# Embedding steps of a language-model tower in another order, with the table gathers issued earlier

## The chip, the cores and the metric

One core of one Trainium2 chip. The metric is the device time of one execution in microseconds (us). TensorE does the matrix products, VectorE (DVE in the rows) and ScalarE (ACT) the elementwise work, GpSimd (POOL) small arithmetic and the indirect gathers and scatters, SyncE (SP) issues plain DMA transfers. Each engine works through its own list of instructions in order and waits on semaphores.

## The reference

Token ids of 128 sequences by 128 positions go through one tower: an embedding by three-tap convolution, a gated attention unit, a second attention with a mixture of experts behind it. The change lies in the first two.

```
# embedding: one row of a table of 8000 x (3 taps x 128) per token
h[t] = table[id[t-1], tap 0] + table[id[t], tap 1] + table[id[t+1], tap 2]
# gated attention unit on hn = layernorm(h), then normed = layernorm(hn)*g + b
v, gate = split(silu(normed @ Wh + bh))
Z   = silu(normed @ Wqk + bqk)
q,k = Z * gamma + beta
A   = square(relu(q @ k.T / 128))
h   = h + (A @ v * gate) @ Wo + bo + hn
# then attention with 8 heads, a mixture of 64 experts (top 2), residuals
```

All arithmetic is in 32-bit floats.

## The kernel before

The kernel has three blocks one after the other: a front block (embedding stage, and the second attention with the routing of tokens), the experts, and a last block that puts the experts' rows back. The change is in the embedding stage, some 390 us at the start.

The stage works on 32 groups of 4 sequences (128 x 512 numbers) in a software pipeline. Every engine runs `body(i)` for i from 0 to 36; in it `on(l)` is true where group i-l exists, so in one step i the engines work on several groups at once: gathers for group i, sums and statistics for i-1, normalisation for i-2, products, gates and q, k for i-3, the attention square for i-4, the gated output for i-5. Instructions of one step are issued in the order in which they are written.

- GpSimd, `body(i)`: small statistics of group i-2 (L195 to L207, among them a power, L200, and behind a wait for VectorE's `mv_done`), then four indirect gathers of group i (L212) into one of three buffers `emb`.
- SyncE: for each group a wait for its gathers and for the sums of two groups before, then four shift transfers of the outer taps by one position (L170, L171, from `emb` into `prev` and `next_`, two buffers each), then two writes of zeros to a table used later (L174).
- VectorE, in order: nt (L343, out of PSUM), the two gated products vg (L349), the two sums of the three taps (L356, L358), statistics (L363, L366), q and k (L371), the rectification r (L377), the bias add to the residual (L380), the output add (L386), the two value adds (L391).
- ScalarE, in order: z (L293), first gate (L296), the square of r (L300), second gate (L303), normalisation n (L308, four pieces), v (L315, two pieces), residual copies (L319, four pieces).
- TensorE, in order: transposes (L233), attention times values (L243), z and first gate (L249, L250), q times k (L257), second gate (L261), output (L268), values (L276, whose second half writes into the bank that the second gate is read from).

The second attention begins its own steps in the last four steps of this stage (`in_turn`), and its later constants wait for the end of the embedding.

Of the kernel before, what the change touches and what calls it, by code (L numbers as in the profile page):

```python
# [18 lines left out]
ALU = mybir.AluOpType  # L19
ACT = mybir.ActivationFunctionType  # L20
AX = mybir.AxisListType.X

P = 128
VOCAB = 8000
TAPS = 3
SEQS = 128
G = 4
GROUPS = SEQS // G
# [20 lines left out]
def after(eng, sem, value):  # L49

    if not isinstance(value, int) or value > 0:
        eng.wait_ge(sem, value)  # L52
# [40 lines left out]


def embedding(nc, s, ins, ctx, held):


    stage = Shared()

    def sb(name, shape, dt=F32):  # L100
        return ctx.enter_context(nc.sbuf_tensor("a_" + name, shape, dt))
# [4 lines left out]
    def sem(name):  # L106
        return held.enter_context(nc.semaphore("a_" + name))

    ids = sb("ids", [P, SEQS], I32)
    emb = [sb(f"emb{i}", [P, G, TAPS * P]) for i in range(3)]  # L110
    prev, next_ = two("prev", [P, G, P]), two("next", [P, G, P])
    wh = sb("wh", [P, 512])
    wqk = sb("wqk", [P, P])
# [4 lines left out]
    h0 = two("h0_", [P, G, P])  # L118
    bn = sb("bn", [P, G, 6])
    mv = two("mv", [P, G, 2])  # L120
# [12 lines left out]
    b_n, b_x, b_y, b_s, b_vt0, b_vt1, b_o = bank  # L133

    loaded, edges, zero_made, zeroed = sem("loaded"), sem("edges"), sem("zero_made"), sem("zeroed")
    emb_in = [sem(f"emb_in{i}") for i in range(3)]
    shifted = [sem(f"shifted{i}") for i in range(2)]
    half_done, h0_done, bn_done, mv_done = sem("half"), sem("h0"), sem("bn"), sem("mv")
    ve_done, pow_done, rs_done, hu_done, hb_done = sem("ve"), sem("pow"), sem("rs"), sem("hu"), sem("hb")
# [14 lines left out]
    def sync(sp):  # L154
        def first_loads():
            for dst, src in ((ids[:], ins["ids"]), (wqk[:], ins["Wqk"]), (wh[:], ins["Wh"]),
                             (wo[:], ins["Wo"].rearrange("(c p) n -> p c n", p=P)),
                             (bv[:], ins["bh"][:, 0:2 * P].to_broadcast([P, 2 * P])),
                             (bo[:], ins["bo"].to_broadcast([P, P]))):
                sp.dma_start(dst, src).then_inc(loaded, 16)  # L160

        def body():
            sp.wait_ge(edges, 4)
            sp.wait_ge(zero_made, 2)

            for i in range(GROUPS):
                sp.wait_ge(emb_in[i % 3], 16 * G * (i // 3 + 1))
                after(sp, h0_done, i - 1)
                for lo, hi in ((0, CUT), (CUT, P - 1)):
                    sp.dma_start(prev[i % 2][lo + 1:hi + 1], emb[i % 3][lo:hi, :, 0:P]).then_inc(shifted[i % 2], 16)  # L170
                    sp.dma_start(next_[i % 2][lo:hi], emb[i % 3][lo + 1:hi + 1, :, 2 * P:3 * P]).then_inc(shifted[i % 2], 16)  # L171
                for part in range(E // GROUPS):
                    at_row = (i * (E // GROUPS) + part) * P
                    sp.dma_start(ins["slot_parts"][at_row:at_row + P], zrow[:]).then_inc(zeroed, 16)  # L174
            sp.wait_ge(zeroed, 16 * E)
        return first_loads, body

    def gpsimd(pool):
        for b in range(2):
            nc.gpsimd.memset(prev[b][:], 0.0).then_inc(edges, 1)  # L180
            nc.gpsimd.memset(next_[b][:], 0.0).then_inc(edges, 1)
        pool.wait_ge(loaded, 16 * LOADS)

        def body(i):
            def on(l):
                return 0 <= i - l < GROUPS

            if on(2):
                m, b = i - 2, i % 2

                pool.wait_ge(mv_done, G * m + G)
                after(pool, n_done, m - 1)
                after(pool, hu_done, m - 1)
                after(pool, rs_done, 2 * m)
                nc.gpsimd.tensor_scalar(ve[:, 0, :], mv[b][:, :, 1], EPS, None, ALU.add).then_inc(ve_done, 1)  # L195
                nc.gpsimd.tensor_scalar(ve[:, 1, :], mv[b][:, :, 1], 1.0 + EPS, EPS * EPS,
                                        ALU.mult, ALU.add).then_inc(ve_done, 1)
                nc.gpsimd.tensor_scalar(nm[:], mv[b][:, :, 0], -1.0, None, ALU.mult).then_inc(ve_done, 1)
                pool.wait_ge(ve_done, 3 * m + 3)
                nc.gpsimd.tensor_tensor(rs[b][:, RS0:RS1 + 1, :].rearrange("p a t -> p (a t)"),  # L200
                                        ve[:].rearrange("p a t -> p (a t)"), s.expo[:],
                                        ALU.pow).then_inc(pow_done, 1)
                pool.wait_ge(pow_done, m + 1)
                nc.gpsimd.tensor_tensor(rs[b][:, MR0:MR1 + 1, :], rs[b][:, RS0:RS1 + 1, :],
                                        nm[:].rearrange("p (a t) -> p a t", a=1).to_broadcast([P, 2, G]),
                                        ALU.mult).then_inc(rs_done, 1)
                nc.gpsimd.tensor_scalar(rs[b][:, ONE_RS0, :], rs[b][:, RS0, :], 1.0, None, ALU.add).then_inc(rs_done, 1)  # L207
            if on(0):

                after(pool, h0_done, i - 2)  # L210
                for t in range(G):
                    nc.gpsimd.indirect_dma_start(  # L212
                        emb[i % 3][:, t, :], None, ins["table"],
                        bass.IndirectOffsetOnAxis(ap=ids[:, i * G + t:i * G + t + 1], axis=0),
                        bounds_check=VOCAB - 1, oob_is_err=False).then_inc(emb_in[i % 3], 16)

        return body

# [63 lines left out]
    def scalar(act):  # L282
        def body(i):
            def on(l):
                return 0 <= i - l < GROUPS
# [4 lines left out]
            if on(3):  # L290
                act.wait_ge(z_ps, g + 1)
                after(act, qk_done, 2 * (g - 1))
                nc.scalar.activation(z[b][:], b_x[:], ACT.Silu, bias=s.vec[:, C_BQK:C_BQK + 1]).then_inc(z_done, 1)  # L293
                after(act, vg_done, 2 * (g - 2))
                act.wait_ge(g_ps, 2 * g + 1)
                nc.scalar.activation(gate[g % 3][:, 0, :], b_y[:], ACT.Silu, bias=s.vec[:, C_BG0:C_BG0 + 1]).then_inc(g_done, 1)  # L296
            if on(4):
                act.wait_ge(r_done, w + 1)
                after(act, vt_ps, 2 * w)
                nc.scalar.activation(at[:], r[:], ACT.Square).then_inc(at_done, 1)  # L300
            if on(3):
                act.wait_ge(g_ps, 2 * g + 2)
                nc.scalar.activation(gate[g % 3][:, 1, :], b_x[:], ACT.Silu, bias=s.vec[:, C_BG1:C_BG1 + 1]).then_inc(g_done, 1)  # L303
            if on(2):
                act.wait_ge(rs_done, 2 * m + 2)
                after(act, nt_ps, m - 1)
# [18 lines left out]
    def vector(dve):  # L325
# [6 lines left out]
        def body(i):  # L332
            def on(l):
                return 0 <= i - l < GROUPS
# [10 lines left out]
            if on(5):  # L345
                after(dve, o_ps, x)
                for ch, bk in enumerate((b_vt0, b_vt1)):
                    dve.wait_ge(vt_ps, 2 * x + 1 + ch)
                    V.tensor_tensor(vg[:, ch, :], bk[:], gate[x % 3][:, ch, :], ALU.mult).then_inc(vg_done, 1)  # L349
            if on(1):  # L350

                dve.wait_ge(emb_in[k1 % 3], 16 * G * (k1 // 3 + 1))
                dve.wait_ge(shifted[a], SHIFTS * 16 * (k1 // 2 + 1))
                after(dve, n_done, k1 - 1)
                after(dve, hu_done, k1 - 1)
                V.tensor_tensor(h0[a][:], prev[a][:], emb[k1 % 3][:, :, P:2 * P], ALU.add).then_inc(half_done, 1)  # L356
                dve.wait_ge(half_done, k1 + 1)
                V.tensor_tensor(h0[a][:], h0[a][:], next_[a][:], ALU.add).then_inc(h0_done, 1)  # L358
                dve.wait_ge(h0_done, k1 + 1)
                after(dve, mv_done, G * k1)  # L360
                after(dve, rs_done, 2 * (k1 - 1))
                for t in range(G):
                    V.bn_stats(bn[:, t, :], h0[a][:, t, :]).then_inc(bn_done, 1)  # L363
                for t in range(G):
                    dve.wait_ge(bn_done, G * k1 + t + 1)
                    V.bn_aggr(mv[a][:, t, :], bn[:, t, :]).then_inc(mv_done, 1)  # L366
            if on(3):
                dve.wait_ge(z_done, g + 1)
                after(dve, sim_ps, g - 1)
# [3 lines left out]
            if on(4):  # L373

                dve.wait_ge(sim_ps, w + 1)
                after(dve, at_done, w)
                V.tensor_scalar(r[:], b_s[:], 0.0, 1.0 / P, ALU.max, ALU.mult).then_inc(r_done, 1)  # L377
            if on(3):
                dve.wait_ge(hu_done, g + 1)
                V.tensor_tensor(seqs(g), seqs(g), bo[:].rearrange("p (t n) -> p t n", t=1).to_broadcast([P, G, P]),  # L380
                                ALU.add).then_inc(hb_done, 1)
            if on(5):

                dve.wait_ge(o_ps, x + 1)
                dve.wait_ge(hb_done, x + 1)
                V.tensor_tensor(seqs(x), b_o[:].rearrange("p (t n) -> p t n", t=G), seqs(x), ALU.add).then_inc(h1_done, 1)  # L386
# [1139 lines left out]
```

## Time and profile before

| | |
|---|---|
| median of three runs | 1506.55 us (1504.38 to 1506.81) |
| the profiled execution, its own time | 1504.35 us |
| its span from first to last instruction | 1502.5 us |
| mean granted TensorE clock | 0.931 of full speed |
| embedding stage | from the start to some 400 us |
| first sum L356 of group 0, group 31 | 24.09 us, 362.19 us |

In rows of a timeline the columns are start and length in us, engine, line, operation, written tile <- read tiles, and the number of instructions merged in the row; in brackets stands how long the engine idled before the row, and what ended that. L343 is line 343 of the kernel before. In rows of waits, the instruction that waited stands left of the arrow and what it waited for on the right, then the total, the number of times and the longest.

### The profile page before, as it was taken

What the parts mean: (1) busy time and instruction counts of PE and PEld (TensorE: products, weight loads), DVE (VectorE), ACT (ScalarE), POOL (GpSimd) and SP (SyncE); (2) the same over time, 40 slices, a digit from 0 to 9 for tenths busy, and PEclk for the clock granted to TensorE, in tenths of its full rate; (3) what the DMA queues carried; (4) which work ended last, traced back from release to release, by engine and by line L of the source; (5) the groups of instructions that cost most, each with busy time, mean ns of one, the idle gap of its engine ahead of it and who ended that gap; (6) DMA issues with size and microseconds to landing.
All of it is one profiled execution on the core that took longest, in us unless ns stands there. A gap on an engine that the chain in (4) does not pass through costs nothing. (4 is left out here: it accounts for less than half of the span.)

```text
span 1502.5 us, 36087 instructions
## 1 busy us (share of the span) xinstructions
PE 1172.9 (78%) x11349; PEld 927.5 (62%) x11350; DVE 908.3 (60%) x2612; ACT 857.5 (57%) x1738; POOL 912.6 (61%) x1188
## 2 busy tenths in 40 slices
PE   1799889889879989888888888824798988988600
PEld 0466667667657777667666666622677777777500
DVE  2588777778656888888788887840222222222177
ACT  1556556566578887777777777511234434334355
POOL 5777677665233888888788888783344444344433
PEclk9899999999989999999999999956799999999855
DMA  5676766764100112111111111101435464335299
GB/s 175 215 232 218 230 200 211 228 205 158 60 6 29 60 57 79 52 50 43 41 39 37 37 38 39 43 31 30 156 130 179 130 206 140 118 106 184 76 343 327
DMA packets 112474, 185.56 MB, mean 123 GB/s; under 512 B 17287, under 2 KB 80310, under 8 KB 110256
## 3 DMA queue, kind: packets, MB, share of 16 engines
q1 hardware_dynamic: 87952, 134.75, 26.7%
q0 software_dynamic: 24352, 48.72, 10.3%
q8 instruction: 84, 1.38, 0.4%
q14 instruction: 86, 0.70, 0.2%
HBM read 92.00 MB, written 87.88 MB: 120 GB/s over the span
## 5 line engine op out<-in xcount | busy, mean ns | idle before, releaser
L645 POOL DMA_INDIRECT slots<-b_rows,b_sidx x256 | 258.6, 1010 | 75.5 <-issue 73.7
L1377 POOL DMA_INDIRECT back<-c_yl,c_dl x101 | 98.2, 972 | 158.8 <-DVE c_yl L1339 134.1
L1305 ACT ACTIVATE c_ht<-c_ph,c_b 128x128 f32<-128x128 f32 x256 | 73.0, 368 | 170.4 <-PE c_ph L1261 170.4
L212 POOL DMA_INDIRECT a_emb<-in_table,a_ids x128 | 139.8, 1092 | 45.7 <-issue 39.1
L984 DVE TENSOR_REDUCE b_mxp<-b_s 128x16 f32<-128x2048 f32 x64 | 146.7, 2293 | 20.7 <-PE b_s L684 19.4
L856 ACT ACTIVATE b_et<-b_s 128x2048 f32<-128x2048 f32 x64 | 119.2, 1862 | 3.8 <-PE b_s L699 3.8
L1297 ACT ACTIVATE c_htl<-c_ph,c_b 128x384 f32<-128x384 f32 (+2 forms) x132 | 75.8, 587 | 56.6 <-PE c_ph L1235 53.5
L1235 PE MATMUL c_ph<-c_xtl,w 128*128 128x384 f32 (+2 forms) x264 | 92.5, 501 | 14.6 <-DVE c_xtl L1330 13.7
L1377 POOL DMA_INDIRECT back<-c_y,c_d x64 | 62.1, 971 | 66.1 <-DVE c_y L1353 50.5
L699 PE MATMUL b_s<-b_qa,b_kp 32*128 32x128 f32 x2048 | 75.1, 283 | 29.3 <-DVE b_mxp L984 27.6
L902 ACT ACTIVATE b_kp<-b_x,b_side 128x512 f32<-128x512 f32 x64 | 46.3, 773 | 81.1 <-PE b_x L800 81.1
L699 PEld LDWEIGHTS b_s<-b_qa,b_kp 32*128 32x128 f32 x2048 | 62.9, 186 | 47.2 <-DVE b_mxp L984 47.0
L684 PE MATMUL b_s<-b_kp,b_q 32*128 32x256 f32 x1024 | 74.3, 404 | 18.2 <-ACT b_et L856 18.1
L1261 PE MATMUL c_ph<-c_xt,w 128*128 128x128 f32 x512 | 74.8, 292 | 16.3 <-issue 13.0
L276 PE MATMUL a_bank<-a_wh,a_nt 128*128 128x256 f32 x256 | 68.8, 398 | 23.0 <-ACT a_gate L303 23.0
L1348 DVE TENSOR_SCALAR c_xt<-c_px,vec 128x128 f32<-128x128 f32 x64 | 26.2, 409 | 96.6 <-PE c_px L1267 96.6
L1261 PEld LDWEIGHTS c_ph<-c_xt,w 128*128 128x128 f32 x512 | 66.3, 202 | 20.7 <-issue 17.3
L1235 PEld LDWEIGHTS c_ph<-c_xtl,w 128*128 128x128 f32 x264 | 46.1, 190 | 52.9 <-DVE c_xtl L1330 19.7
L1272 PE MATMUL c_py<-w,c_ht 128*128 128x128 f32 x512 | 72.9, 288 | 2.3 <-issue 2.3
L300 ACT ACTIVATE a_at<-a_r 128x512 f32<-128x512 f32 x32 | 20.2, 630 | 92.3 <-DVE a_r L377 92.3
L268 PEld LDWEIGHTS a_bank<-a_wo,a_vg 128*128 128x128 f32 x512 | 62.0, 192 | 15.9 <-issue 14.3
L200 POOL TENSOR_TENSOR a_rs<-a_ve,expo 128x8 f32<-128x8 f32 x32 | 69.7, 2178 | 2.7
(171 smaller groups left out, 3229.1 us busy)
## 6 DMA issues: line engine op xcount, KB each, us to landing
w<-in_w SPq DMA_DIRECT2D x64, 576.0 KB
slots<-a_zrow SPq DMA_DIRECT2D x64, 528.0 KB, 4.3
back<-b_zeros SPq DMA_DIRECT2D x16, 1024.0 KB, 3.9
d_got<-back SPq DMA_DIRECT2D x32, 512.0 KB, 5.7
out<-d_res POOLq DMA_DIRECT2D x32, 256.0 KB, 5.5
a_prev<-a_emb SPq DMA_DIRECT2D x32, 224.0 KB
a_next<-a_emb SPq DMA_DIRECT2D x32, 224.0 KB
c_x<-slots SPq DMA_DIRECT2D x64, 66.0 KB, 3.8
```

Source lines behind the costliest of these rows:

```text
L212: nc.gpsimd.indirect_dma_start(emb[i % 3][:, t, :], None, ins["table"], bass.IndirectOffsetOnAxis(ap=ids[:, i * G + t:i * G + t + 1], axis=0),
L645: nc_g.indirect_dma_start(ins["slots"], bass.IndirectOffsetOnAxis(ap=sidx[:, 2 * (z * G + t) + kk:2 * (z * G + t) + kk + 1], axis=0), rows ...
L684: last = nc.tensor.matmul(p_s[:, pair_cols(r4, half)], q[c][lane4, t * P:(t + 1) * P], kp[c][lane4, :, t * P:(t + 1) * P], start=True, sto ...
L699: last = nc.tensor.matmul(p_s[:, at:at + P], kp[buf][lane4, eo, t * P:(t + 1) * P], qa[h][lane4, 2 * half + eo, :], start=True, stop=True)
L856: nc.scalar.activation(et[h][:].rearrange("p a k n -> p (a k n)"), p_s[:], ACT.Exp).then_inc(ex_done, 1)
L984: V.tensor_reduce(mxp[:, 16:16 + 4 * P].rearrange("p (k r z) -> p r k z", k=4, z=32)[:, :, :, 0], p_s[:].rearrange("p (r k j) -> p r k j", ...
L1235: nc.tensor.matmul(p_h[ch][:, 0:n * P], w12[b1_][:, ch * P:(ch + 1) * P], xtl[:, first * P:(first + n) * P], start=True, stop=True).then_i ...
L1261: last = nc.tensor.matmul(p_h[b1_ % 2][:, ch * P:(ch + 1) * P], w12[b1_][:, ch * P:(ch + 1) * P], xt0[:], start=True, stop=True)
L1272: last = nc.tensor.matmul(p_y[:, 0:P], ht0[b2_ % 2][:, ch, :], w12[b2_][:, FF + ch * P:FF + (ch + 1) * P], start=(ch == 0), stop=(ch == FC ...
L1297: nc.scalar.activation(htl[:, ch, first * P:(first + n) * P], p_h[ch][:, 0:n * P], ACT.Gelu_apprx_tanh, bias=b1[:, bass.ds(e * FC + ch, 1) ...
L1305: nc.scalar.activation(ht0[b % 2][:, ch, :], p_h[b % 2][:, ch * P:(ch + 1) * P], ACT.Gelu_apprx_tanh, bias=b1[:, bass.ds(e * FC + ch, 1)]) ...
L1377: nc.gpsimd.indirect_dma_start(ins["back"], bass.IndirectOffsetOnAxis(ap=index, axis=0), rows, None, bounds_check=2 * TOKENS - 1, oob_is_e ...
```

## The change

Three things change, all in the embedding stage. GpSimd issues the gathers of group i+1 in step i (those of groups 0 and 1 both in step 0), and there are four `emb` buffers with a semaphore each. ScalarE's square comes behind the second gate. On VectorE the order becomes: nt, gated products, q and k, r, the two sums, the bias add, the statistics, the output add, the value adds. The arithmetic is the same.

```diff
 def embedding(nc, s, ins, ctx, held):
+    AHEAD = 4
...
-    emb = [sb(f"emb{i}", [P, G, TAPS * P]) for i in range(3)]
+    emb = [sb(f"emb{i}", [P, G, TAPS * P]) for i in range(AHEAD)]
...
-    emb_in = [sem(f"emb_in{i}") for i in range(3)]
+    emb_in = [sem(f"emb_in{i}") for i in range(AHEAD)]
...
-                sp.wait_ge(emb_in[i % 3], 16 * G * (i // 3 + 1))
+                sp.wait_ge(emb_in[i % AHEAD], 16 * G * (i // AHEAD + 1))
                 after(sp, h0_done, i - 1)
...
-            if on(0):
-
-                after(pool, h0_done, i - 2)
-                for t in range(G):
-                    nc.gpsimd.indirect_dma_start(
-                        emb[i % 3][:, t, :], None, ins["table"],
...
+            for e in (0, 1) if i == 0 else (i + 1,):
+                if e < GROUPS:
+                    after(pool, h0_done, e - AHEAD + 1)
+                    for t in range(G):
+                        nc.gpsimd.indirect_dma_start(
+                            emb[e % AHEAD][:, t, :], None, ins["table"],
...
+            if on(3):
+                act.wait_ge(g_ps, 2 * g + 2)
+                nc.scalar.activation(gate[g % 3][:, 1, :], b_x[:], ACT.Silu, bias=s.vec[:, C_BG1:C_BG1 + 1]).then_inc(g_done, 1)
             if on(4):
                 act.wait_ge(r_done, w + 1)
                 after(act, vt_ps, 2 * w)
                 nc.scalar.activation(at[:], r[:], ACT.Square).then_inc(at_done, 1)
-            if on(3):
-                act.wait_ge(g_ps, 2 * g + 2)
-                nc.scalar.activation(gate[g % 3][:, 1, :], b_x[:], ACT.Silu, bias=s.vec[:, C_BG1:C_BG1 + 1]).then_inc(g_done, 1)
...
+            if on(3):
+                dve.wait_ge(z_done, g + 1)
+                after(dve, sim_ps, g - 1)
+                for dst, ga, be in ((q, C_GA0, C_BE0), (k, C_GA1, C_BE1)):
...
+            if on(4):
+
+                dve.wait_ge(sim_ps, w + 1)
+                after(dve, at_done, w)
+                V.tensor_scalar(r[:], b_s[:], 0.0, 1.0 / P, ALU.max, ALU.mult).then_inc(r_done, 1)
             if on(1):
...
                 dve.wait_ge(shifted[a], SHIFTS * 16 * (k1 // 2 + 1))
...
                 V.tensor_tensor(h0[a][:], h0[a][:], next_[a][:], ALU.add).then_inc(h0_done, 1)
+            if on(3):
+                dve.wait_ge(hu_done, g + 1)
+                V.tensor_tensor(seqs(g), seqs(g), bo[:].rearrange("p (t n) -> p t n", t=1).to_broadcast([P, G, P]),
+                                ALU.add).then_inc(hb_done, 1)
+            if on(1):
                 dve.wait_ge(h0_done, k1 + 1)
...
                     V.bn_aggr(mv[a][:, t, :], bn[:, t, :]).then_inc(mv_done, 1)
-            if on(3):
-                dve.wait_ge(z_done, g + 1)
...
-            if on(4):
...
-            if on(3):
-                dve.wait_ge(hu_done, g + 1)
...
```

SyncE's list changes only in the buffer and semaphore that it names (`i % AHEAD`).

## Rows read from the trace of the kernel before

**Rows 1.** Stretch, its us; PE, PEld, DVE, ACT, POOL busy; clock, DMA share, GB/s.

```profile
61.98:359.80 297.82, 267.77 (x1568) 205.53 (x1568) 235.73 (x540) 180.57 (x378) 214.73 (x270) 0.97 0.68 217
```

**Rows 2.** Timeline of VectorE: the first sum of groups 4, 5 and 31.

```profile
65.45 0.68 DVE L356 TENSOR_TENSOR a_h<-a_prev,a_emb 128x512 f32<-128x512 f32 x1
...
75.45 0.68 DVE L356 TENSOR_TENSOR a_h<-a_prev,a_emb 128x512 f32<-128x512 f32 x1
...
362.19 0.68 DVE L356 TENSOR_TENSOR a_h<-a_prev,a_emb 128x512 f32<-128x512 f32 x1
```

**Rows 3.** The waits between 60 and 350 us, over some 26 steps.

```profile
ACT a_at L300 <- DVE a_r L377: 80.0, 26, 5.3
...
DVE a_h L356 <- DMA a_next<-a_emb: 19.7, 16, 3.0
PE a_bank L276 <- ACT a_gate L303: 19.7, 16, 2.9
```

**Rows 4.** Timeline, GpSimd and VectorE: statistics, last gather, sum, statistics.

```profile
198.51 0.42 POOL L195 TENSOR_SCALAR a_ve<-a_mv 128x4 f32<-128x4 f32 x1 [1.13 <-DVE a_mv L366]
...
206.94 1.38 POOL L212 DMA_INDIRECT a_emb<-in_table,a_ids  x1 [0.30 <-issue]
...
219.23 0.69 DVE L356 TENSOR_TENSOR a_h<-a_prev,a_emb 128x512 f32<-128x512 f32 x1 [2.39 <-DMA a_next<-a_emb]
...
221.93 0.42 POOL L195 TENSOR_SCALAR a_ve<-a_mv 128x4 f32<-128x4 f32 x1 [3.05 <-DVE a_mv L366]
```

**Rows 5.** Timeline of all engines in the step from 65.45 to 75.45.

```profile
68.85 0.68 DVE L377 TENSOR_SCALAR a_r<-a_bank 128x512 f32<-128x512 f32 x1
...
69.56 0.63 ACT L300 ACTIVATE a_at<-a_r 128x512 f32<-128x512 f32 x1 [2.31 <-DVE a_r L377]
...
70.10 0.67 ACT L303 ACTIVATE a_gate<-a_bank,vec 128x512 f32<-128x512 f32 x1
...
70.67 1.63 ACT L308 ACTIVATE a_n<-a_h,a_rs 128x128 f32<-128x128 f32 x4
...
72.36 0.66 PE L233 MATMUL a_bank<-ident,a_n 128*128 128x128 f32 x4 [0.40 <-ACT a_n L308]
...
73.06 0.81 DVE L343 TENSOR_SCALAR a_nt<-a_bank,vec 128x512 f32<-128x512 f32 x1 [0.38 <-PE a_bank L233]
```

**Rows 6.** Timeline of TensorE: two transpositions at the end of the stage.

```profile
369.10 0.65 PE L233 MATMUL a_bank<-ident,a_n 128*128 128x128 f32 x4 [0.41 <-ACT a_n L308]
...
378.36 0.60 PE L233 MATMUL a_bank<-ident,a_n 128*128 128x128 f32 x4
```

**Rows 7.** Timeline of VectorE and ScalarE, around 209 us and around 370 us.

```profile
206.75 0.69 DVE L356 TENSOR_TENSOR a_h<-a_prev,a_emb 128x512 f32<-128x512 f32 x1 [0.85 <-DMA a_next<-a_emb]
...
211.96 0.68 DVE L391 TENSOR_TENSOR a_vpre<-a_bank,a_bv 128x512 f32<-128x512 f32 x1
...
368.73 0.69 DVE L391 TENSOR_TENSOR a_vpre<-a_bank,a_bv 128x512 f32<-128x512 f32 x1 [0.34 <-PE a_bank L276]
...
370.00 1.63 ACT L319 ACTIVATE h_all<-a_h,a_rs 128x128 f32<-128x128 f32 x4
...
372.44 0.69 ACT L293 ACTIVATE a_z<-a_bank,vec 128x512 f32<-128x512 f32 x1 [0.81 <-PE a_bank L249]
```

**Rows 8.** GpSimd: timeline rows, and shortest, median and longest (ns) of two lines.

```profile
75.27 1.00 POOL L212 DMA_INDIRECT a_emb<-in_table,a_ids  x1 [0.30 <-issue]
...
320.75 0.23 POOL L195 TENSOR_SCALAR a_ve<-a_mv 128x4 f32<-128x4 f32 x1
...
328.37 1.00 POOL L212 DMA_INDIRECT a_emb<-in_table,a_ids  x1 [0.30 <-issue]
...
L200 POOL TENSOR_TENSOR a_rs<-a_ve,expo x28: 1674/2294/2298, 47.5 to 346.1; 128x8 f32<-128x8 f32 x28
...
L212 POOL DMA_INDIRECT a_emb<-in_table,a_ids x116: 994/1015/1503, 39.0 to 353.3; - x116
```

**Rows 9.** Timeline of GpSimd at the start: the first group's statistics.

```profile
26.79 0.25 POOL L195 TENSOR_SCALAR a_ve<-a_mv 128x4 f32<-128x4 f32 x1 [6.64 <-DVE a_mv L366]
```

More of the change, by code:

```diff
@@ L166, in body @@
             for i in range(GROUPS):
-                sp.wait_ge(emb_in[i % 3], 16 * G * (i // 3 + 1))
+                sp.wait_ge(emb_in[i % AHEAD], 16 * G * (i // AHEAD + 1))
                 after(sp, h0_done, i - 1)
                 for lo, hi in ((0, CUT), (CUT, P - 1)):
-                    sp.dma_start(prev[i % 2][lo + 1:hi + 1], emb[i % 3][lo:hi, :, 0:P]).then_inc(shifted[i % 2], 16)
-                    sp.dma_start(next_[i % 2][lo:hi], emb[i % 3][lo + 1:hi + 1, :, 2 * P:3 * P]).then_inc(shifted[i % 2], 16)
+                    sp.dma_start(prev[i % 2][lo + 1:hi + 1], emb[i % AHEAD][lo:hi, :, 0:P]).then_inc(shifted[i % 2], 16)
+                    sp.dma_start(next_[i % 2][lo:hi], emb[i % AHEAD][lo + 1:hi + 1, :, 2 * P:3 * P]).then_inc(shifted[i % 2], 16)
                 for part in range(E // GROUPS):
@@ L207, in body @@
                 nc.gpsimd.tensor_scalar(rs[b][:, ONE_RS0, :], rs[b][:, RS0, :], 1.0, None, ALU.add).then_inc(rs_done, 1)
-            if on(0):
-                after(pool, h0_done, i - 2)
-                for t in range(G):
-                    nc.gpsimd.indirect_dma_start(
-                        emb[i % 3][:, t, :], None, ins["table"],
-                        bass.IndirectOffsetOnAxis(ap=ids[:, i * G + t:i * G + t + 1], axis=0),
-                        bounds_check=VOCAB - 1, oob_is_err=False).then_inc(emb_in[i % 3], 16)
+            for e in (0, 1) if i == 0 else (i + 1,):
[4 more added lines that the diff above has]
+                            emb[e % AHEAD][:, t, :], None, ins["table"],
+                            bass.IndirectOffsetOnAxis(ap=ids[:, e * G + t:e * G + t + 1], axis=0),
+                            bounds_check=VOCAB - 1, oob_is_err=False).then_inc(emb_in[e % AHEAD], 16)
         return body
@@ L349, in body @@
                     V.tensor_tensor(vg[:, ch, :], bk[:], gate[x % 3][:, ch, :], ALU.mult).then_inc(vg_done, 1)
[L350 to L366, printed above, removed]
             if on(3):
@@ L377, in body @@
                 V.tensor_scalar(r[:], b_s[:], 0.0, 1.0 / P, ALU.max, ALU.mult).then_inc(r_done, 1)
+            if on(1):
+                dve.wait_ge(emb_in[k1 % AHEAD], 16 * G * (k1 // AHEAD + 1))
+                dve.wait_ge(shifted[a], SHIFTS * 16 * (k1 // 2 + 1))
+                after(dve, n_done, k1 - 1)
+                after(dve, hu_done, k1 - 1)
+                V.tensor_tensor(h0[a][:], prev[a][:], emb[k1 % AHEAD][:, :, P:2 * P], ALU.add).then_inc(half_done, 1)
+                dve.wait_ge(half_done, k1 + 1)
+                V.tensor_tensor(h0[a][:], h0[a][:], next_[a][:], ALU.add).then_inc(h0_done, 1)
             if on(3):
@@ L381, in body @@
                                 ALU.add).then_inc(hb_done, 1)
+            if on(1):
+                dve.wait_ge(h0_done, k1 + 1)
+                after(dve, mv_done, G * k1)
+                after(dve, rs_done, 2 * (k1 - 1))
+                for t in range(G):
+                    V.bn_stats(bn[:, t, :], h0[a][:, t, :]).then_inc(bn_done, 1)
+                for t in range(G):
+                    dve.wait_ge(bn_done, G * k1 + t + 1)
+                    V.bn_aggr(mv[a][:, t, :], bn[:, t, :]).then_inc(mv_done, 1)
             if on(5):
```

## The prediction, made before the changed kernel was run

> **What bounds the kernel now.** Three kinds of view were read. First the busy time over the 27 full steps of the embedding stage [rows 1]: TensorE is busy 267.77 of 297.82 us, VectorE 235.73, GpSimd 214.73 (its own idle gaps between gathers not counted), and the 16 DMA engines 0.68 of the time at 217 GB/s. No engine is full, but one is near. Then the start of the first sum (L356), which comes once a step [rows 2]: group 4 at 65.45, group 31 at 362.19, so 296.74 us for 27 steps, 10.99 each. Yet the step from 65.45 to 75.45 took exactly 10.00. The chain of waits [rows 3] says that two different things are late. L356 waits for the shifted data (a_next) in 16 of some 26 steps, 19.7 us in all; and in every step ScalarE stands at the square (L300) waiting for VectorE's rectification (L377), 80.0 us in all. Behind the square stands the second gate, and TensorE's last product (L276) waits for that gate 19.7 us.
>
> The steps with late data are a loop [rows 4]. GpSimd starts the small statistics at 198.51; the last of the four gathers that follow starts at 206.94 and takes 1.38, to 208.32; its rows land, SyncE issues the shifts, and L356 gets the data at 219.23, 10.91 us after the gather's end; GpSimd can start the statistics of that same group at 221.93. So 23.42 us go round between one group's statistics and those of the group two later: 11.7 per step. This loop runs over two steps because gather i is issued behind the statistics of group i-2.
>
> The steps with the data in time are another loop [rows 5], with the first sum at 75.45 [rows 2] closing it: r at 68.85, the square at 69.56 (the engine idle 2.31 before it), the gate, the normalisation at 70.67, the transposes at 72.36, nt at 73.06, the gated products, then the sums at 75.45, statistics, q and k, and r again, 10.00 after the last. Here r stands behind 2.5 us of sums and statistics that it doesn't need.
>
> **The change part by part.** Nothing is added in arithmetic: the same instructions run in another order, with 128 gathers and the same shifts.
>
> Gathers two groups ahead. Gather e now stands behind the statistics of group e-3. The loop of [rows 4] therefore has three steps for its 23.42 us, plus about 0.7 for the bias add (L380, as wide an operation as L356) that now stands between the sums and the statistics: 24.1 / 3 = 8.0 us per step, below every other bound here. So the 19.7 us at L356 should go, as long as the landing does not become much longer: it has 3 x (9.45 - 8.0) = 4.3 us to spare. The fourth buffer costs a wait for sums done three groups before, which the statistics wait has already passed: nothing. On SyncE the shift of group i still waits for the sums of group i-2 and for its gather; both come earlier than needed, and the zero writes behind it in that queue are the same.
>
> The new order. r needs only q, k of the step before (through L257), so it now comes as soon as VectorE has made this step's q and k. The square stands behind the second gate, which needs only TensorE's L261; ScalarE never stops in front of that gate again. What is late next is found by going round the loops that are left:
>
> - TensorE alone. Near the end of the stage the sums are gone and its queue runs without a stop: from one transposition to the next 378.36 - 369.10 = 9.26 [rows 6]. This is the floor.
> - VectorE and ScalarE together. From L356 to the first L391, VectorE ran 206.75 to 211.96 without idling [rows 7]: 5.21 us for the sums, statistics, q, k, r, the bias add and the output add. In the new order the same instructions stand between z and the first L391; the second L391 adds 0.68 at most before its end counts, so 5.9. From the start of the second L391 (368.73) to that of the residual copies L319 (370.00) 1.27, these 1.63, then z 0.69 [rows 7]: 3.6, since z is now wanted at once and stands behind the copies on ScalarE. Together 9.5; neighbouring rows overlap a little (the gate at 70.10 with 0.67 reaches past 70.67 [rows 5]), so 9.25 to 9.5.
> - VectorE has lost the filling between the gated products and q: it will idle up to 0.9 there in front of z. This is inside the loop above, not on top of it. Behind z wait q, k, r, the sums and everything else of VectorE.
> - GpSimd. Its step with hardly any disturbance ran from 320.75 to 328.37 + 1.00 = 329.37 [rows 8]: 8.62. The same group shows what disturbance does: the power takes 1.674 at best and 2.294 in most steps, a gather 0.994 at best and 1.503 at worst. The long gather at 206.94 started 0.19 after the sum L356 [rows 4, 7], while the one at 75.27 started 0.18 before the sum at 75.45 [rows 2, 8] and took 1.00. So I read that a gather waits when it starts inside one of VectorE's SBUF-only operations, by up to 0.51 on these rows. In the new order the statistics end in front of PSUM work of VectorE (output add, L391, nt, gated products) and should run at their short times; in exchange the second to fourth gathers start among q, k, both sums and the bias add. Between 0 (they slip between) and 4 x 0.51 = 2.04 (all at worst): 8.6 to 10.7. I take two of four hit, 8.62 + 2 x 0.4 = 9.4, the value nearest to the present steps, in which at most one of four is hit. A GpSimd that lags has room: counted from the second L391's start, its statistics end at about 2, and the normalisation that wants them, behind r and the square, starts at about 5.9.
>
> On the lock the Trainium skill, "SBUF — State Buffer", section "SBUF: two separate sides", says that VectorE and GpSimd hold the shared ports exclusively for a whole instruction and the loser blocks fully. By that the gathers' delays would be whole operations, up to 1.2 us where two stand back to back; the trace has shown no more than 0.51 so far.
>
> So a steady step of 9.45 us, between 9.25 and 9.7.
>
> Start of the stage. behind the second group's gathers GpSimd idles 6.64 until 26.79 [rows 9]; the third group's four gathers, some 1.0 each with 0.30 ahead of each [rows 8], now fit there. From 26.79 GpSimd runs steps of 8.62 without a wait: gathers of group 3 until 35.4, of group 4 until 44.0; 10.91 later [rows 4] the sum of group 4 could start, at 54.9. VectorE's own order puts it at about 55.5. Before it was 65.45 [rows 2]: 10 us, between 6 and 12.
>
> End of the stage. In the new step the sums start 3.6 for z, 0.9 for q and k and 0.6 for r after the second L391, nt 0.7 after it, so 4.4 us lie between nt and the sums; before it was 75.45 - 73.06 = 2.4 [rows 2, 5]; from the last sum to the end of the stage there are thus 2 us less. The stages behind start from the stage's end and have nothing moved in them.
>
> Sum: 10 + 27 x (10.99 - 9.45) + 2 = 10 + 41.6 + 2 = 53.6 us. The profiled execution took 1504.35 us by its own time (span 1502.5); 1504.35 - 53.6 = 1450.8. The median of the runs shown lies 2.2 above it, so 1453.
>
> **Rivals.**
> First, the step stays near 10.0. Either GpSimd is hit by three or four of its gathers and becomes the bound, or the wait for z on VectorE costs what the freed r gives. For it: GpSimd worked 198.51 to 208.32, 9.81 us, in the step of [rows 4] with one gather hit. Against it: its lag has 4 us to spend and its statistics get shorter. 10 + 27 x 0.99 + 2 = 39, so 1468.
>
> Second, the data stay late. The DMA engines work 0.68 x 11.03 = 7.5 us per step [rows 1]; in 9.45 us that is 0.79 of the time, and each shift may land later. If half of the waits stay, about 10.5 per step: 10 + 13 + 2 = 25, so 1481. Against it: 4.3 us of slack in the new loop.
>
> Third, nothing changes: the gathers are issued behind statistics as before, and the landing stretches by as much as they are early. The loop of three steps would have to take 33 us instead of 24. Nothing on the rows stretches so; 1506.
>
> Fourth, the other side: GpSimd's gathers meet VectorE's SBUF work so often that GpSimd sets a longer step than now. It decides from 11.43 per step (12 us are won at both ends, 27 x 0.44 lost), that is 2.8 us of delay on 8.62. Four gathers at the worst row and the statistics at their long times give 8.62 + 2.04 + 0.8 = 11.5, which is only just there; with delays of whole back-to-back operations 12.4, then 27 x 1.4 - 12 = 26 us slower, 1532. By the quoted rule this would be the case to fear. Against it: the gather that started ahead of L356 [rows 8] was not lengthened, and a delayed GpSimd drifts out of the busy part of VectorE's step.
>
> **How the numbers follow.** Two tenths of a per cent (3 us) is about what a measurement of this kernel tells from none. The forecast (step 9.25 to 9.7) has 0.66 and spans 1443 to 1462; the step near 10, 0.22; late data 0.07; nothing 0.015; slower 0.035. The likeliest time is 1453. The low end takes a step of 9.25 with 12 us at the start and 2 at the end: 1504.35 - 61 + 2.2 = 1445.5, and 2 less for what the rows can't settle at the start. The high end reaches over the first rival to a step of some 10.4: 12 + 16 = 28 us, 1478. Left out is some 1 in 10. Faster 0.95, same 0.015, slower 0.035.
>
> **What would show it.** L356 without a wait for a_next behind the first few groups; the first sums' interval at 9.3 to 9.7 instead of 10.99; the square's long wait for r gone and TensorE's wait at L276 for the second gate near nothing; a new wait of VectorE for z in front of L371; L200 nearer 1.7 than 2.3 and gathers of 1.2 to 1.4 on average. TensorE over 0.95 busy in the stage. The prediction is wrong if L356 still waits, if GpSimd has no idle time in front of L195 and the interval is 10 or more, or if the stages behind the embedding change by more than a few us.

## The result and the profile after

| | before | after |
|---|---|---|
| median, 4 runs each | 1505.47 us (1502.19 to 1506.81) | 1437.38 us (1433.21 to 1443.73) |
| ratio of the two, 95% interval | | 0.9581 (0.955 to 0.9611) |
| profiled execution, span | 1504.35, 1502.5 us | 1433.21, 1431.4 us |
| first sum of group 4, of group 31 | 65.45, 362.19 us | 56.55, 306.03 us |
| first q product of the second attention | 395.3 us | 335.4 us |
| from there to the first row of the last block | 1036.5 us | 1025.4 us |

The change made the kernel 68 us faster where 53.6 were forecast, and 1437 lies below the low end of the range. The quotient of the two medians is 0.9548, just outside the interval of the recorded ratio, 0.9581: these first runs show the change at its large end. Added lines shift the line numbers by two, further down by three: the sums L356, L358 are now L369, L371; nt L343 is L345; q and k L371 is L356; r L377 is L362; the bias add L380 is L374; the value adds L391 are L394; z, v, residual copies L293, L315, L319 are L295, L317, L321; the transposes L233 are L235; the power L200 is L202 and the gathers L212 are L214.

The start of the first sum in the kernel after [rows 2]:

```profile
56.55 0.68 DVE L369 TENSOR_TENSOR a_h<-a_prev,a_emb 128x512 f32<-128x512 f32 x1
65.72 0.68 DVE L369 TENSOR_TENSOR a_h<-a_prev,a_emb 128x512 f32<-128x512 f32 x1
...
306.03 0.68 DVE L369 TENSOR_TENSOR a_h<-a_prev,a_emb 128x512 f32<-128x512 f32 x1
```

249.48 us for 27 steps, 9.24 each; most steps are 9.20 or 9.21, one is 10.19. The busy time of these 27 steps in the kernel after, columns as in [rows 1], shows TensorE busy 248.82 of 249.48 us, at a granted clock of 1.00:

```profile
56.55:306.03 249.48, 248.82 (x1567) 203.16 (x1566) 223.48 (x541) 181.13 (x378) 200.31 (x267) 1.00 0.82 259
```

The waits of the kernel after between 60 and 300 us [rows 3]:

```profile
ACT a_v L317 <- DVE a_vpre L394: 36.1, 26, 2.3
...
DVE a_q L356 <- ACT a_z L295: 23.3, 26, 0.9
...
DVE a_h L369 <- DMA a_next<-a_emb: 0.9, 1, 0.9
```

The square's wait for r (80.0 us) and TensorE's wait for the second gate (19.7) are gone from these waits, and the wait for shifted data is one of 0.9. VectorE now waits 0.90 for z in every step. One step of the kernel after, all engines (timeline):

```profile
152.15 1.28 DVE L394 TENSOR_TENSOR a_vpre<-a_bank,a_bv 128x512 f32<-128x512 f32 x2
152.15 0.60 PE L235 MATMUL a_bank<-ident,a_n 128*128 128x128 f32 x4
...
152.92 1.17 ACT L317 ACTIVATE a_v<-a_vpre 128x512 f32<-128x512 f32 x2 [1.35 <-DVE a_vpre L394]
...
154.00 1.63 ACT L321 ACTIVATE h_all<-a_h,a_rs 128x128 f32<-128x128 f32 x4
...
155.53 0.67 ACT L295 ACTIVATE a_z<-a_bank,vec 128x512 f32<-128x512 f32 x1
...
156.24 0.55 DVE L356 TENSOR_SCALAR a_q<-a_z,vec 128x512 f32<-128x512 f32 x1 [0.90 <-ACT a_z L295]
...
157.18 0.69 DVE L362 TENSOR_SCALAR a_r<-a_bank 128x512 f32<-128x512 f32 x1
...
158.04 0.69 ACT L301 ACTIVATE a_gate<-a_bank,vec 128x512 f32<-128x512 f32 x1 [1.00 <-PE a_bank L263]
...
161.35 1.28 DVE L394 TENSOR_TENSOR a_vpre<-a_bank,a_bv 128x512 f32<-128x512 f32 x2
161.36 0.60 PE L235 MATMUL a_bank<-ident,a_n 128*128 128x128 f32 x4
```

Value add, v, residual copies, z, q, r and back to the value add close without a gap, 9.20; TensorE goes round without a gap in the same 9.21. GpSimd has no idle time in front of its statistics either. So three loops look equally tight, and the rows alone can't say which one holds the others.

### The profile page after: what moved, and what is told of

It is laid out like the page before. It is cut to its first block and busy times, and to the rows that moved or that the text cites. A ratio compares the mean times of both kernels' runs of the same rounds, so it can differ in the third digit from the quotient of the medians.

```text
span 1431.4 us, 36087 instructions
## 1 busy us (share of the span) xinstructions
PE 1140.8 (80%) x11349; PEld 916.0 (64%) x11350; DVE 896.0 (63%) x2612; ACT 857.7 (60%) x1738; POOL 899.2 (63%) x1188
## 5 line engine op out<-in xcount | busy, mean ns | idle before, releaser
L214 POOL DMA_INDIRECT a_emb<-in_table,a_ids x128 | 145.9, 1140 | 41.5 <-issue 36.6
L987 DVE TENSOR_REDUCE b_mxp<-b_s 128x16 f32<-128x2048 f32 x64 | 146.7, 2293 | 19.7 <-PE b_s L687 18.6
L892 ACT ACTIVATE b_rows<-b_xa,b_rs 128x128 f32<-128x128 f32 x128 | 52.8, 484 | 31.7 <-POOL b_rs L635 31.7
L1275 PE MATMUL c_py<-w,c_ht 128*128 128x128 f32 x512 | 69.7, 280 | 1.7 <-issue 1.7
L724 PE MATMUL b_v<-b_et,b_vone 128*32 128x128 f32 x2048 | 69.2, 276 | 0.3 <-DVE b_base L1066 0.3
L1247 PE MATMUL c_pyl<-w,c_htl 128*128 128x128 f32 x520 | 63.1, 279 | 6.3 <-ACT c_htl L1300 6.3
```

Source lines behind the costliest of these rows:

```text
L214: nc.gpsimd.indirect_dma_start(emb[e % AHEAD][:, t, :], None, ins["table"], bass.IndirectOffsetOnAxis(ap=ids[:, e * G + t:e * G + t + 1], ...
L987: V.tensor_reduce(mxp[:, 16:16 + 4 * P].rearrange("p (k r z) -> p r k z", k=4, z=32)[:, :, :, 0], p_s[:].rearrange("p (r k j) -> p r k j", ...
L1275: last = nc.tensor.matmul(p_y[:, 0:P], ht0[b2_ % 2][:, ch, :], w12[b2_][:, FF + ch * P:FF + (ch + 1) * P], start=(ch == 0), stop=(ch == FC ...
```

## The experiments

Each ratio compares a run with runs of the kernel before that were made beside it. The embedding stage is best read by its own marks, as the time behind it varies from execution to execution: in eleven of the profiles here the stretch from the first q product to the last block is 1031 to 1041 us, whatever was changed in the embedding. The two kernels with products left out have other work in the experts (423.3 and 431.4 us from the first of it to the last block, 388.7 to 399.9 in the other profiles), so only their embedding stage is compared.

| run | group 4, group 31 | us per step | first q | median | ratio (95%) |
|---|---|---|---|---|---|
| before | 65.45, 362.19 | 10.99 | 395.3 | 1505.47 | |
| e_before_again | 66.71, 365.93 | 11.08 | 399.0 | 1510.33 | 0.9988 (0.9947 to 1.0028) |
| e_scalar | 66.47, 361.83 | 10.94 | 394.0 | 1506.91 | 0.9991 (0.9964 to 1.0017) |
| e_vector | 63.42, 363.89 | 11.13 | 393.5 | 1498.61 | 0.9946 (0.9914 to 0.9979) |
| e_gathers | 60.67, 330.90 | 10.01 | 364.0 | 1470.86 | 0.9764 (0.972 to 0.9808) |
| e_gath_sca | 59.70, 315.39 | 9.47 | 347.6 | 1457.91 | 0.9649 (0.9615 to 0.9683) |
| e_gath_vec | 57.28, 306.98 | 9.25 | 336.7 | 1444.36 | 0.9574 (0.9531 to 0.9617) |
| after | 56.55, 306.03 | 9.24 | 335.4 | 1437.38 | 0.9581 (0.955 to 0.9611) |
| e_after_again | 56.95, 305.65 | 9.21 | 335.0 | 1446.31 | 0.961 (0.9564 to 0.9655) |
| e_copies_early | 56.31, 305.14 | 9.22 | 334.5 | 1445.13 | 0.9635 (0.9605 to 0.9665) |
| e_pe_less | 56.65, 304.37 | 9.17 | 332.3 | 1469.5, not compared | |
| e_both | 57.01, 304.02 | 9.15 | 332.0 | 1472.59, not compared | |
| e_pool_more | 58.22, 314.69 | 9.50 | 344.1 | 1452.63 | 0.9613 (0.9568 to 0.9657) |
| e_ids_first | 52.67, 302.85 | 9.27 | 332.2 | 1442.6 | 0.9536 (0.9505 to 0.9566) |

**The parts alone.** The gathers with `AHEAD = 4`, both orders as before:

> Gathers two ahead with four buffers alone, both orders as before. Theory (the late data are one loop, r behind the sums another, of 10.00 us): the wait for a_next goes, the step falls from 10.99 to 10.0, the start gains 9 us: 1469 us (1462 to 1475). Rival (the order on VectorE carries the change, the gathers were only late because the steps were long): under 10 us, 1495 or more.

```profile
200.69 0.68 DVE L358 TENSOR_TENSOR a_h<-a_prev,a_emb 128x512 f32<-128x512 f32 x1
...
204.81 0.63 ACT L302 ACTIVATE a_at<-a_r 128x512 f32<-128x512 f32 x1 [2.26 <-DVE a_r L379]
...
210.69 0.68 DVE L358 TENSOR_TENSOR a_h<-a_prev,a_emb 128x512 f32<-128x512 f32 x1
```

Met in the step and the time: the timeline shows a step of 10.00, and from group 5 on all steps but two are 9.99 to 10.01, with the square still waiting for r. Missed at the start, where 4.8 us are won and not 9. The granted clock of the stage is 1.00 here and was 0.97 before [rows 1], but that did not make the step of 10.99: before, too, it was 1.00 in all 27 steps but four, each of them right behind a step of some 12.5 us or more, and the other 23 average 10.92. VectorE's order alone:

```diff
+            if on(3):
+                dve.wait_ge(z_done, g + 1)
...
+            if on(4):
...
+                V.tensor_scalar(r[:], b_s[:], 0.0, 1.0 / P, ALU.max, ALU.mult).then_inc(r_done, 1)
             if on(1):
...
+            if on(3):
+                dve.wait_ge(hu_done, g + 1)
...
             if on(1):
```

> The new order on VectorE alone, gathers and ScalarE as before. Theory: the two-step data loop stays and grows by the bias add in front of the statistics, 0.35 us a step: slower than before, 1510 to 1535 us, with longer waits for a_next. Rival (the order carries the change): 1480 or less.

```profile
97.87 0.68 DVE L367 TENSOR_TENSOR a_h<-a_prev,a_emb 128x512 f32<-128x512 f32 x1
...
110.63 0.69 DVE L367 TENSOR_TENSOR a_h<-a_prev,a_emb 128x512 f32<-128x512 f32 x1 [3.47 <-DMA a_next<-a_emb]
...
119.81 0.68 DVE L367 TENSOR_TENSOR a_h<-a_prev,a_emb 128x512 f32<-128x512 f32 x1
```

Missed in sign: the time fell by 0.5% instead of rising. The loop that was expected did set the step. Steps with the data in time are 9.2 here, as in the kernel after, but late ones of 10.3 to 13.8 stand between them; the two shown take 21.94, as two of 10.99 did before, and the mean is 11.13, against 10.99 and 11.08 in the two profiles of before. So the step grew by 0.14 at most where 0.35 for the bias add was expected. Against that, 2.0 us are won at the start and 3.5 from the first sum of group 31 to the first q product. The first q product comes 1.8 us earlier than before; where the rest of the 0.5% lies the profile doesn't show. ScalarE's order alone:

> The square behind the second gate alone. Theory: TensorE no longer waits for the gate, but the data loop sets the step: 1498 to 1506 us. Rival (the gate's wait of 19.7 us was on the path): 1490 or less.

Met in the stage, 10.94 per step, with TensorE's wait for the second gate gone from the waits; the time, 1506.91, is 0.9 above what was expected. With VectorE's order but without ScalarE's:

> Gathers and VectorE's order, ScalarE as before. Theory: r now comes before the second gate's product is done, so the square fits in front of the gate for nothing: the step stays at 9.21 and the time is that of the whole change, 1434 to 1444 us. Rival (the gate behind the square still delays TensorE): a step of 9.6 or more, 1450 or more.

Met in the embedding stage, 9.25 per step and the first q product 1.3 us later than after; the time, 1444.36, is 0.4 above what was expected. And without VectorE's:

> Gathers two ahead and the square behind the second gate, VectorE's order as before. Theory (the step of 10.00 is the loop r, square, gate, normalisation, transposes, nt, sums, statistics, r): the gate, 0.55 us, drops out of the loop, step 9.45, first sum of group 31 near 316. Rival (ScalarE's order matters nowhere): 10.0, near 331.

```profile
211.29 0.68 DVE L358 TENSOR_TENSOR a_h<-a_prev,a_emb 128x512 f32<-128x512 f32 x1
...
220.77 0.68 DVE L358 TENSOR_TENSOR a_h<-a_prev,a_emb 128x512 f32<-128x512 f32 x1
...
230.19 0.68 DVE L358 TENSOR_TENSOR a_h<-a_prev,a_emb 128x512 f32<-128x512 f32 x1
```

Met: 9.48 and 9.42 in turn. So the loop of [rows 5] is what it was taken for: with the gate out of it, it is shorter by 0.55, as was expected of the gate. ScalarE's order is worth 16 us in the stage beside the gathers alone, and about 1 beside VectorE's order.

**What holds the step of 9.21.** Two small products fewer on TensorE, and ScalarE's copies ahead of v, alone and together:

```diff
-                    for ch in range(2):
+                    for ch in range(2 if t < 2 else 1):
...
+            if on(2):
+                for t in range(G):
...
+                last.then_inc(hu_done, 1)
             if on(3):
...
-            if on(2):
-                for t in range(G):
```

> The changed kernel with 2 of the 8 small output products of each step left out (the second half of the sum for two of four sequences is missing from the result), 0.43 us of TensorE a step. If TensorE alone sets the step of 9.21: 8.8, some 13 us less than the changed kernel. If the loop of VectorE and ScalarE (value add, v, residual copies, z, q and k) or GpSimd sets it: 9.2. If loop and TensorE are level: 9.1 to 9.2, within 4 us.

> The changed kernel with ScalarE's residual copies in front of v instead of behind it, where ScalarE waits 1.34 us a step anyway; this shortens the loop of VectorE and ScalarE by some 1.3 us. If TensorE or GpSimd sets the step: 9.21 as before, within 3 us of the changed kernel, and z waits for TensorE. If the loop sets it: under 9.1.

> Both of these edits (the same two products are missing). If TensorE and the loop are what holds the step: 8.8 to 8.9, 10 to 13 us less than the changed kernel. If GpSimd, whose timeline has no idle time either, holds it: 9.2, no gain.

With less TensorE work (timeline), TensorE stops for nt, and the loop through the copies sets 9.17:

```profile
161.06 1.28 DVE L394 TENSOR_TENSOR a_vpre<-a_bank,a_bv 128x512 f32<-128x512 f32 x2
...
162.90 1.63 ACT L321 ACTIVATE h_all<-a_h,a_rs 128x128 f32<-128x128 f32 x4
163.10 0.30 PEld L251 LDWEIGHTS a_bank<-a_nt,a_wqk 128*128 128x128 f32 x2 [0.33 <-DVE a_nt L345]
...
165.14 0.55 DVE L356 TENSOR_SCALAR a_q<-a_z,vec 128x512 f32<-128x512 f32 x1 [0.90 <-ACT a_z L295]
```

With the copies early (waits), z no longer comes behind them but waits for TensorE, and the step stays at 9.21:

```profile
ACT a_z L295 <- PE a_bank L251: 33.2, 26, 1.3
```

With both (waits), 9.13 to 9.14, not the 8.8 expected: TensorE still waits for nt, and z for TensorE, so a third loop, nt, z, q, r, sums, value adds, nt, sits at 9.13:

```profile
ACT a_z L295 <- PE a_bank L251: 31.3, 26, 1.2
...
PEld a_bank L251 <- DVE a_nt L345: 7.8, 26, 0.3
```

TensorE sets the step of the kernel after, at 9.21; ScalarE's copies would allow 9.17 and VectorE 9.13. The case "level" of the first of these expectations is the one that came. No wait of e_both names GpSimd in its steady steps. How near it is to setting the step, a write of zeros on it tells:

```diff
...
+            if on(2):
+                after(pool, pad_done, m)
+                nc.gpsimd.memset(pad[:], 0.0).then_inc(pad_done, 1)
```

> The changed kernel with one write of zeros over 512 columns more on GpSimd in each step, some 0.5 us, behind the gathers. GpSimd's timeline shows no idle time in the changed kernel. If it sets the step: 9.7, first sum of group 31 near 320, 14 us more. If it only trails VectorE and TensorE, and settles where one or two of its instructions are held up: 9.2 to 9.3, first sum of group 31 at 306 to 309.

Between the two: seven early steps of 9.5 to 10.6, then 9.17 to 9.23 for 17 steps, then two of 9.7 and 10.8, and group 31 at 314.69. Two steps of GpSimd's timeline, early and late, and ScalarE's wait in the early one show how:

```profile
95.32 0.54 POOL L222 MEMSET a_pad<- 128x512 f32 x1
95.95 0.50 POOL L199 TENSOR_SCALAR a_ve<-a_mv 128x4 f32<-128x4 f32 x1
...
99.06 0.71 POOL L208 TENSOR_TENSOR a_rs<-a_rs,a_nm 128x8 f32<-128x8 f32 x1
99.75 0.66 POOL L211 TENSOR_SCALAR a_rs<-a_rs 128x4 f32<-128x4 f32 x1
...
100.45 1.65 ACT L315 ACTIVATE a_n<-a_h,a_rs 128x128 f32<-128x128 f32 x4 [1.50 <-POOL a_rs L211]
...
207.74 0.54 POOL L222 MEMSET a_pad<- 128x512 f32 x1
208.38 0.24 POOL L199 TENSOR_SCALAR a_ve<-a_mv 128x4 f32<-128x4 f32 x1
...
211.03 0.20 POOL L208 TENSOR_TENSOR a_rs<-a_rs,a_nm 128x8 f32<-128x8 f32 x1
211.21 0.23 POOL L211 TENSOR_SCALAR a_rs<-a_rs 128x4 f32<-128x4 f32 x1
```

Early, four of its small operations are longer while VectorE works on SBUF (three are shown: 0.50 for 0.24, 0.71 for 0.20, 0.66 for 0.23), ScalarE's normalisation waits 1.50 for their result, and GpSimd does set the step. Later the list starts 1.4 us ahead of VectorE's q instead of 0.1 behind it, the same operations are short, and with half a microsecond more work GpSimd goes round in 9.21. So it had room to spare in the kernel after, and did not set the 9.13 of e_both either. The first rival of the prediction is real for some steps, but half a microsecond of work away.

**The rest of the gain.** The kernel after once more, and the kernel before once more:

> The changed kernel once more, for a second profile. The embedding stage comes out the same to within 0.5 us (first sum of group 31 near 306). Theory (what it gained behind the embedding, 11 us in the first profile, is the granted clock of that execution): the stretch from the first q of the second attention to the last block is 1030 to 1040 us here, not 1025, with a lower clock near the start of the experts or of the second attention. Rival (the change has a lasting effect there): 1025 again, within 2.

> The kernel before once more, for a second profile and as a check of the scatter. Theory: the embedding stage repeats to within some 3 us (first sum of group 31 at 360 to 365), since its waits for data vary; from the first q to the last block 1030 to 1045 us; ratio 0.997 to 1.003.

Busy time of two stretches (second attention's first part, then the experts) in three profiles, columns as in [rows 1]; first the kernel after:

```profile
335.40:426.10 90.70, 73.33 (x994) 54.32 (x994) 54.24 (x135) 66.09 (x111) 33.11 (x63) 1.00 0.10 39
...
972.10:1360.80 388.70, 332.48 (x2261) 279.30 (x2261) 92.94 (x291) 150.08 (x389) 160.83 (x166) 0.97 0.44 142
```

The same kernel in e_after_again:

```profile
335.00:430.10 95.10, 77.71 (x994) 57.85 (x994) 54.21 (x135) 66.12 (x111) 33.17 (x62) 0.95 0.10 37
...
976.90:1373.50 396.60, 337.97 (x2261) 282.65 (x2261) 92.99 (x292) 150.43 (x390) 161.05 (x166) 0.95 0.43 139
```

And the kernel before:

```profile
395.30:489.70 94.40, 77.50 (x994) 57.88 (x994) 54.20 (x135) 66.12 (x111) 33.11 (x62) 0.95 0.10 38
...
1035.30:1431.80 396.50, 339.10 (x2261) 284.32 (x2261) 93.02 (x291) 150.08 (x389) 160.71 (x166) 0.94 0.43 139
```

The same instructions in each. In its first profile the kernel after had a granted clock of 1.00 and 0.97 in these stretches, in its second 0.95 and 0.95, like the kernel before, and took 4.4 and 7.9 us more. From the first q product to the last block it took 1038.5 us this time, the kernel before 1036.5 and 1040.8. Both were expected so, but for group 31 of the kernel before, which came 0.9 later than the 365 expected; the first q product repeats to 0.4 us after, to 3.7 before. So the 11 us behind the embedding in the first profile belong to that execution. The eight runs of the changed kernel lie between 1433.21 (mean clock 0.945) and 1447.12 (0.935), their median at 1441.8.

**A version beyond.** GpSimd waits at the start for all six first loads, 4.55 us in the kernel after, though the gathers need the ids alone:

```diff
+            sp.dma_start(ids[:], ins["ids"]).then_inc(ids_in, 16)
...
-        pool.wait_ge(loaded, 16 * LOADS)
+        pool.wait_ge(ids_in, 16)
```

> The changed kernel, but GpSimd waits for the token ids alone before its first gather and no longer for all six first loads. The first gather starts at 5 to 6 instead of 9.6, all steps follow it: first sum of group 31 at 302, 4 us less than the changed kernel. Rival (the start is bound by the weights or by TensorE's first step): 306.

```profile
5.78 1.27 POOL L216 DMA_INDIRECT a_emb<-in_table,a_ids  x1 [0.67 <-issue]
```

Group 31 at 302.85, some 3 us earlier than after rather than 4, as a few steps of 9.6 to 10.0 come on the way. It has the lowest ratio of all, 0.9536 (0.9505 to 0.9566); its interval overlaps those of the kernel after.

## Why the prediction was wrong

What the change takes away was right: the late data and the loop through the square. What the sum had wrong is the length of the step that is left, and what the range left out is how much an execution can gain or lose in the stages behind. In the profiled execution:

- Start: 65.45 - 56.55 = 8.9 us, forecast 10.
- Steady steps: 296.74 - 249.48 = 47.3, forecast 41.6. This is the step of the prediction that failed: "So a steady step of 9.45 us, between 9.25 and 9.7". It is 9.24 on average and 9.21 mostly. The value leaned on two loops that do not bind. For VectorE and ScalarE whole durations were added, 9.5, where neighbouring rows overlap; e_pe_less shows 9.17. For GpSimd two of four gathers were taken as hit by 0.4 each, 9.4; in the kernel after one is hit by 0.50, the first takes 1.23, against 1.16 in the kernel before, and e_pool_more shows that the list has half a microsecond to spare. The floor of 9.26 on TensorE, read from [rows 6], was the bound, and itself 0.05 too long. With the other two loops at their measured size it would have been the largest term; 0.2 us too much over 27 steps made the 5.7 us.
- End: 33.1 us from the first sum of group 31 to the first q product before, 29.4 after: 3.7, forecast 2.
- Stages behind: forecast 0, 11.1 in this profile. e_after_again takes it back, so 0 stands for the change itself; but one execution differs from the next by more than ten us there, with the granted clock, and the range made no room for that. The changed kernel's own runs spread over 14 us, and the range's low end lay 10 below the forecast.

Together 71.0 in the profiled execution, of which 59.9 lie in the embedding stage where 53.6 were forecast. Of the 15.6 us between 1453 and 1437.4, then, 6.3 come from the embedding and 1.1 from the median of before. The 8.2 that remain are put down to the stages behind the embedding; only one of these four runs has a profile that shows it. Without them the time would have been some 1445.6, inside the range, as the median of the second four runs is, 1446.31. So the mis-sized step alone would not have taken the time out of the range; the luck of the first four runs did that.

The single steps. The two-step data loop set the step before (e_gathers, e_vector); the step of 10.00 with the data in time was the loop through r, square and gate (e_gath_sca). The 10 us forecast for the start were reasoned from the gathers, and these alone bring 4.8; the rest of the 8.9 comes with the orders. Both moves of order were costed together, and the prediction didn't see that ScalarE's is worth almost nothing beside VectorE's. VectorE's new idle time in front of z, up to 0.9 forecast, is 0.90, inside the loop. The rivals: the step near 10 did not come, but it needs only 0.5 us more on GpSimd to come for some seven steps; late data did not come, though the DMA share rose to 0.82; a longer step than before was never near.

The power runs at 1.675 in the median now, as forecast, and the gathers at 1.14 on average, not 1.2 to 1.4. Here is the one gather of a step that is clearly hit, and the next one, in the timeline of GpSimd and VectorE of the kernel after:

```profile
157.04 1.23 POOL L214 DMA_INDIRECT a_emb<-in_table,a_ids  x1 [0.17 <-issue]
157.79 0.68 DVE L369 TENSOR_TENSOR a_h<-a_prev,a_emb 128x512 f32<-128x512 f32 x1
...
158.51 0.69 DVE L371 TENSOR_TENSOR a_h<-a_h,a_next 128x512 f32<-128x512 f32 x1
158.58 1.50 POOL L214 DMA_INDIRECT a_emb<-in_table,a_ids  x1 [0.30 <-issue]
...
159.12 0.69 DVE L374 TENSOR_TENSOR h_all<-h_all,a_bo 128x512 f32<-128x512 f32 x1
159.72 0.86 DVE L381 BATCH_NORM_STATS2 a_bn<-a_h 128x6 f32<-128x128 f32 x4
...
160.38 1.00 POOL L214 DMA_INDIRECT a_emb<-in_table,a_ids  x1 [0.30 <-issue]
```

It starts 0.07 into the second sum and takes 0.50 longer than the 1.00 of the next two. The bias add stands right behind that sum, and the gather is not held up by it as well. The delay is about what is left of one operation, and the fourth rival, which was costed with two in a row, finds no support. The gather at 160.38 starts inside the statistics, which work in SBUF alone, and takes its usual 1.00, as do all 24 that start there between 60 and 300 us (0.99 to 1.01); so the prediction's reading, that any SBUF-only operation holds a gather up, was too wide. The Trainium skill, "SBUF — State Buffer", section "SBUF: two separate sides", has the loser block for the whole instruction of the other, and names, among others, VectorE operations with two inputs in SBUF for it (beside GpSimd ones that read SBUF), as the sums are and the statistics are not; the 0.50 of some 0.6 left agrees, and the reading of up to 1.2 us that the prediction made of it does not. The same section gives the ports to whoever starts first; the first sum at 157.79 starts inside the gather of 157.04 and takes its usual 0.68, so here the gather does not hold VectorE for its whole length.

## What to carry to other kernels

When every engine's loop comes out within a few per cent of the same length, size each from the distances between starts in the rows, not from whole durations added up, and take the largest as the step: here 9.21, 9.17 and 9.13, each found by taking the one above it out. Break a loop through a transfer by moving the issue one step ahead before touching any order, since an order gains next to nothing while late data pay it back (e_vector, 0.5%), and the orders were worth another 29 us in the stage once the data came in time. Forecast the whole program with the spread of its untouched stages, which here was larger than the error in the changed one.

## What the runs showed of the hardware

- A full list need not be a bound. In the kernel after GpSimd's steps are first 8.6 to 9.3 and then 9.20 to 9.22 for 18 steps, with no idle time in front of the statistics. With 0.54 us more work in each step it also came to 9.21, at a place where its gathers took 1.26, 1.01, 1.00 and 1.00 instead of 1.23, 1.50, 1.00 and 1.00.
- The same 994 matrix products of the second attention's first part took 90.70 us at a granted clock of 1.00 and 95.10 at 0.95, one kernel in two executions. In the second the clock fell to 0.50, the lower of its two levels, three times for some 3.5 us (from about 349, 373 and 390), each time shortly after TensorE had paused for about 2 us. Pauses as long stand in the first execution at about the same places, with the clock at 1.00 throughout; why it fell in one and not in the other is left open.
- The DMA engines carried 259 GB/s at a share of 0.82 in the embedding stage, against 217 and 0.68 before, with one wait for data of 0.9 us in 26 steps.
